# Layer norm scaling on GpSimd, transposes among the first projections, capped filler and two context buffers in an attention and feed-forward kernel on eight cores

**Profile.** The page is one execution under the profiler, slowest core; times in us unless marked ns, Lnnn a source line. Parts: engine busy times, 40 slices in busy tenths (PEclk is TensorE's granted clock), DMA queues, the critical chain, the costliest instruction groups (busy, mean ns, idle before and its releaser), DMA issues.

```text
span 2448.6 us, 47042 instructions; the slowest of 8 cores (2437.7 to 2448.6 us)
## 1 busy us (share of the span) xinstructions
PE 2265.9 (93%) x16533; PEld 1107.7 (45%) x16640; DVE 1017.3 (42%) x2112; ACT 1219.0 (50%) x1442; POOL 90.5 (4%) x173
## 2 busy tenths in 40 slices
PE   2678989999999989999999999999999999999997
PEld 1334445554455545555433444444444444444443
DVE  3666485755847476574742121121212112121211
ACT  2458879898898979899894111011111111111110
POOL 0000101001000000000000000000000000000000
PEclk9789999999999999999999999999999999999999
DMA  6220433003220130000035557474745647474652
GB/s 182 72 83 23 70 68 66 10 10 66 42 45 10 30 57 17 8 13 6 12 79 176 143 147 213 118 234 128 221 144 162 200 121 235 123 228 133 185 143 81
DMA packets 114125, 251.16 MB, mean 103 GB/s; under 512 B 14064, under 2 KB 22384, under 8 KB 111600
## 3 DMA queue, kind: packets, MB, share of 16 engines
q1 hardware_dynamic: 98208, 178.94, 24.8%
q0 software_dynamic: 15696, 69.22, 12.2%
HBM read 250.20 MB, written 44.04 MB: 120 GB/s over the span
## 4 chain that ended last, share of the span: by engine, by line
PE 81%; DVE 6%; ACT 5%; issue 4%; DMA 3%; SPq 0%; DVEq 0%; ACTq 0%; POOL 0%; POOLq 0%
PE CC L470 17%; PE SS L605 17%; PE FF L470 11%; PE SS L628 9%; PE SS L533 8%; PE FF L605 8%; ACT PR L662 5%; PE FF L628 5%; PE SS L617 3%; DMA lnx<-wsc 2%; PE FF L617 2%; DMA VT<-x 1%; DVE nrm L704 1%; PE FF L484 1%; PE CC L594 1%
## 5 line engine op out<-in xcount | busy, mean ns | idle before, releaser
L662 ACT ACTIVATE PR<-SS 128x1024 bf16<-128x1024 f32 (+1 forms) x1088 | 1013.1, 1002 | 163.2 <-PE SS L533 156.4
L470 PE MATMUL CC<-PR,VT 64*128 64x512 bf16 (+3 forms) x4608 | 625.8, 362 | 35.0 <-DVE nrm L704 25.4
L533 PE MATMUL SS<-QK 64*128 64x512 bf16 (+3 forms) x2304 | 425.6, 363 | 60.6 <-ACT PR L662 37.1
L605 PE MATMUL SS<-xnT,lnx 128*128 128x512 bf16 x2008 | 452.3, 379 | 6.4 <-DMA lnx<-wsc 4.3
L470 PEld LDWEIGHTS CC<-PR,VT 64*128 64x128 bf16 x4608 | 224.9, 94 | 259.6 <-issue 177.8
L470 PE MATMUL FF<-xnT,wqk 64*128 64x512 bf16 x2048 | 312.5, 383 | 7.3 <-DVE xnT L732 4.9
L605 PEld LDWEIGHTS SS<-xnT,lnx 128*128 128x128 bf16 x2048 | 199.2, 98 | 242.5 <-issue 6.5
L672 ACT ACTIVATE PR<-SS 128x512 bf16<-128x512 f32 x128 | 76.4, 597 | 368.7 <-PE SS L605 368.7
L533 PEld LDWEIGHTS SS<-QK 64*128 64x128 bf16 x2304 | 134.7, 94 | 261.7 <-issue 205.3
L605 PE MATMUL FF<-xnT,lnx 128*128 128x512 bf16 x998 | 229.6, 379 | 1.5 <-issue 0.2
L830 DVE TENSOR_TENSOR QK<-PR,SS 128x512 bf16<-128x512 bf16 x128 | 88.0, 688 | 339.9 <-PE SS L605 339.9
(11 more groups left out here) (68 smaller groups left out, 1339.6 us busy)
## 6 DMA issues: line engine op xcount, KB each, us to landing
lnx<-wsc SPq DMA_DIRECT2D x576, 256.0 KB, 2.7
wsc<-wf_l POOLq DMA_DIRECT2D x72, 256.0 KB, 4.0
VT<-x POOLq DMA_DIRECT2D x32, 512.0 KB, 10.4
out<-VT POOLq DMA_DIRECT2D x32, 512.0 KB, 4.6
lnx<-x SPq DMA_DIRECT2D x17, 512.0 KB, 4.2
ctx_d<-cbs SPq DMA_DIRECT2D x64, 128.0 KB, 1.9
VT<-x SPq DMA_DIRECT2D x15, 512.0 KB, 5.5
wqk<-ctx_d POOLq DMA_DIRECT2D x4, 1024.0 KB, 14.7
```

What stands on the lines that cost most here:

```text
L470: return pe.matmul(out, w[r], x[r], start=start, stop=stop, skip_group_check=True, tile_position=(64 * h, 0))
L533: mm = pe.matmul(Sl[(s + 1) % 2][:, h * 512 + off:h * 512 + off + w], Ks[g % 2][64 * h:64 * h + 64, j * 128:(j + 1) * 128], q[64 * h:64 * ...
L605: mm = pe.matmul(b, W[n % NW][:, d * 128:(d + 1) * 128], xnT3[:, d, t * 512:(t + 1) * 512], start=(d == 0), stop=(d == NDC - 1), skip_grou ...
L662: act.activation(P3[s % 8][:, :, 0:w], Sl3[s % 2][:, :, 0:w], AF.Exp, scale=0.125).then_inc(s_exp, 1)
```

**Old kernel.**

| | before |
|---|---|
| time, median of 3 (lowest to highest) | 2450.08 us (2449.96 to 2452.89) |
| profiled execution, its own time | 2450.33 us |
| span of its slowest core, granted TensorE clock (mean of that core) | 2448.6 us, 0.984 |
| TensorE busy, share of the span | 2265.9 us, 93% |
| ScalarE | 1219.0 us, 50% |
| VectorE | 1017.3 us, 42% |
| GpSimd | 90.5 us, 4% |

**Task.**

```python
def _layernorm(x, axis=-1, eps=1e-5):
    m = jnp.mean(x, axis=axis, keepdims=True)
    v = jnp.var(x, axis=axis, keepdims=True)
    return (x - m) / jnp.sqrt(v + eps)
...
    # x: (8, 4096, 1024); 16 heads of 64; hidden size 3072
    x = L0_attn_x
    xn = _layernorm(x, axis=-1)
    s = _L0_attn_ref(xn, ...)        # q, k, v = xn @ W.T + b; rotary q, k; causal softmax(q k / 8) v; @ Wo.T + bo
    g = _silu(_L0_ffn_ref(xn, ...))  # (silu(xn @ wg.T) * (xn @ wu.T)) @ wd.T, int32 weights / 127
    x = x + s * g
    return x
```

**Change tried.**

- The scaling of a row tile moves from ScalarE (`scale * x + bias`) to GpSimd (`(x - mean) * scale`). The small VectorE operation that made the bias goes. Statistics, logarithm and exponential are now made for two row tiles at a time, and stand 1 to 3 slots ahead of the transposes for the first 8 row tiles, and 2 to 6 slots ahead afterwards (before: 2 to 8).
- In the order of the filler the transposes of the next token block stand between the value projections of this one, for all blocks.
- `_place` gives a step no further filler unit once its TensorE work has reached an estimated 1,060 ns, unless the unit is due.
- `UA` and `UB` have two buffers each, so a context eviction waits for the normalisation of the group before the last. The queries have 8 buffers, one for each token block, instead of 10; the value bias is kept in two parts of 256 columns; rotary tables are loaded block by block.
- GpSimd's DMA issues (weights for the projections, conversion of the feed-forward weights) are placed by slot: one conversion every 12 slots from slot 100 on.

```diff
@@ _order
-        f = [("T", 0, 0, 0), ("T", 0, 0, 1),
-             ("P", 0, 0, 0), ("T", 0, 1, 0), ("V", 0, 0, 0), ("T", 0, 1, 1), ("V", 0, 0, 1),
-             ("P", 0, 1, 0), ("V", 0, 1, 0), ("V", 0, 1, 1)]
-        for tt in range(2, nIT):
-            f += [("T", 0, tt, 0), ("T", 0, tt, 1),
-                  ("P", 0, tt, 0), ("V", 0, tt, 0), ("V", 0, tt, 1)]
+        f = [("T", 0, 0, 0), ("T", 0, 0, 1)]
+        for tt in range(nIT):
+            f += [("P", 0, tt, 0)]
+            for half in range(2):
+                f += [("V", 0, tt, half)] + ([("T", 0, tt + 1, half)] if tt + 1 < nIT else [])
@@ _place
+        room = 1060
...
-            while n < len(self.fill) and acc > 0 and early[n] <= s and (ended < s - (2 if s > 45 else 1) or s < due[n] + 2 < 45 and self.fill[n][0] != "T"):
+            left = room - pe.get(s, 0)
+            while n < len(self.fill) and acc > 0 and early[n] <= s and (left > 0 or s >= due[n]) and (ended < s - (2 if s > 45 else 1) or s < due[n] + 2 < 45 and self.fill[n][0] != "T"):
                 acc -= cost[self.fill[n][0]] / 16
+                left -= cost[self.fill[n][0]] / 16
@@ _vector_jobs
-            arrive.append((s + 1, 1, G, "N", ends.get(G + 1, 1 << 30) - 1))
+            arrive.append((s + 1, 1, G, "N", ends.get(G + 2, 1 << 30) - 1))
...
+        self.stats_at, self.rstd_at, self.xnorm_at = {}, {}, {}
         for rt, s in self.t_slot.items():
-            fixed[s - 8] = fixed.get(s - 8, 0) + 1600
-            fixed[s - 4] = fixed.get(s - 4, 0) + 150
+            if rt % 2 == 0:
+                a, b, c = (3, 2, 1) if rt < 8 else (6, 3, 2)
+                self.stats_at.setdefault(s - a, []).append(rt)
+                self.rstd_at.setdefault(s - b, []).append(rt)
+                self.xnorm_at.setdefault(s - c, []).append(rt)
+                fixed[s - a] = fixed.get(s - a, 0) + 3200
@@ buffers
-        QK = sb("QK", [128, 10 * 512 + 2 * S], BF16)
+        QK = sb("QK", [128, 8 * 512 + 2 * S], BF16)
-        nrm = sb("nrm", [128, 4 * 1024], BF16)
+        nrm = sb("nrm", [128, 6 * 1024], BF16)
-        bvb = sb("bvb", [128, D], F32)
+        bvb = sb("bvb", [128, 512], F32)
-        UA, UB, TD, RB = [nrm[:, i * 1024:(i + 1) * 1024].bitcast(F32) for i in range(4)]
+        TD, RB = [nrm[:, i * 1024:(i + 1) * 1024].bitcast(F32) for i in range(2)]
+        UA, UB = [[nrm[:, i * 1024:(i + 1) * 1024].bitcast(F32) for i in (k, k + 1)] for k in (2, 4)]
@@ gpsimd
-                pool.wait_ge(s_exp, 4)
-                pool.dma_start(out=wq_s[1], in_=wq_l[1]).then_inc(s_wq[1], 16)
...
-                conv = list(range(NWT))
-                for g in range(NG):
-                    for w in conv[12 * g:12 * g + 12]:
...
+                for s in SLOTS:
+                    for r0 in plan.xnorm_at.get(s, []):
+                        pool.wait_ge(s_rstd, r0 // 2 + 1)
+                        for rt in range(r0, r0 + 2):
+                            if rt >= 3:
+                                pool.wait_ge(s_fill, 2 * plan.at["T", 0, (rt - 3) // 4, (rt - 3) % 4 // 2] + (rt - 3) % 2 + 1)
+                            pool.tensor_scalar(xnb[rt % 3], xl[rt % 6], lnag[:, 2 * rt:2 * rt + 1], lnsc[:, rt:rt + 1],
+                                               ALU.subtract, ALU.mult).then_inc(s_xnb, 1)
+                    if s == 20:
+                        pool.dma_start(out=wq_s[1], in_=wq_l[1]).then_inc(s_wq[1], 16)
...
+                    if s >= 100 and s % 12 == 0 and converted < NWT:
+                        if converted > 0:
+                            pool.wait_ge(s_conv, 16 * converted)
+                        pool.dma_start(out=wsc[converted], in_=wf_l[converted]).then_inc(s_conv, 16)
+                        converted += 1
@@ sync
+                def load_tables(tt):
+                    cols = slice(tt * 512, tt * 512 + 512)
+                    sp.dma_start(out=ctab[:, cols], in_=ctab_d[:, cols]).then_inc(s_tab[tt], 16)
+                    sp.dma_start(out=stab[:, cols], in_=stab_d[:, cols]).then_inc(s_tab[tt], 16)
...
                 for s in SLOTS:
+                    for r0 in plan.xnorm_at.get(s, []):
+                        for rt in range(r0 + 6, r0 + 8):
+                            if rt < nRT:
+                                load_x(rt)
@@ scalar
-                    for rt in rt_at.get(s + 5, []):
-                        q = rt
-                        act.wait_ge(s_aggr, rt + 1)
...
-                        act.activation(xnb[rt % 3], xl[rt % 6], AF.Identity, bias=lnbi[:, rt:rt + 1],
-                                       scale=lnsc[:, rt:rt + 1]).then_inc(s_xnb, 1)
+                    for rt in plan.rstd_at.get(s, []):
+                        act.wait_ge(s_aggr, rt + 2)
+                        act.activation(lnlg[:, rt:rt + 2], lnag3[:, rt:rt + 2, 1], AF.Ln, bias=epsv).then_inc(s_lnl, 1)
+                        act.wait_ge(s_lnl, rt // 2 + 1)
+                        act.activation(lnsc[:, rt:rt + 2], lnlg[:, rt:rt + 2], AF.Exp, scale=-0.5).then_inc(s_rstd, 1)
@@ vector
                 def context_evict(G):
-                    if G > 0:
-                        dve.wait_ge(s_cn, 2 * G)
-                    for h, u in ((0, UA), (1, UB)):
-                        dve.wait_ge(s_ctx, 2 * plan.group_end[G])
-                        dve.tensor_copy(u, C[h]).then_inc(s_cev, 1)
+                    if G > 1:
+                        dve.wait_ge(s_cn, 2 * G - 2)
+                    dve.wait_ge(s_ctx, 2 * plan.group_end[G])
+                    dve.tensor_copy(UA[G % 2], C[0]).then_inc(s_cev, 1)
+                    dve.tensor_copy(UB[G % 2], C[1]).then_inc(s_cev, 1)
...
                     dve.wait_ge(s_rec, G + 1)
+                    if G > 0:
+                        dve.wait_ge(s_cn, 2 * G)
                     dve.transpose(RB3, rden.unsqueeze(2).broadcast_to([128, 16, 32])).then_inc(s_rb, 1)
...
-                        G = plan.group_index(g, tt)
-                        dst = Qs[G % 10]
+                        dst = Qs[tt]
+                        if g > 0:
+                            dve.wait_ge(s_qk, 2 * (plan.first[g - 1, tt] + 4 * tt + 3))
...
-                for s in SLOTS:
-                    for rt in rt_at.get(s + 4, []):
-                        ln_shift(rt)
+                for s in SLOTS:
                     for n in plan.fill_done.get(s, []):
...
                         fill_evict(n)
-                    for rt in rt_at.get(s + 8, []):
-                        ln_stats(rt)
                     for _ in range(plan.jobs_ops.get(s, 0)):
                         next(job)
+                    for rt in plan.stats_at.get(s, []):
+                        ln_stats(rt)
+                        ln_stats(rt + 1)
```

More of the change, by code:

```diff
@@ L287, in build_program @@
         ctab, stab = tabs[:, 0:S], tabs[:, S:2 * S]
-        Qs = [QK[:, i * 512:(i + 1) * 512] for i in range(10)]
-        Ks = [QK[:, 5120 + i * S:5120 + (i + 1) * S] for i in range(2)]
+        Qs = [QK[:, i * 512:(i + 1) * 512] for i in range(8)]
+        Ks = [QK[:, 4096 + i * S:4096 + (i + 1) * S] for i in range(2)]
         Vs = [VT[:, i * nJT * 192:(i + 1) * nJT * 192] for i in range(3)]
@@ L321, in build_program @@
         tpb = [c.bitcast(BF16) for c in C]
-        s_id, s_tab, s_tab2 = sem("s_id"), sem("s_tab"), sem("s_tab2")
+        s_id, s_tab = sem("s_id"), [sem(f"s_tab{i}") for i in range(nIT)]
+        s_bv = [sem("s_bv0"), sem("s_bv1")]
         s_small, s_one = sem("s_small"), sem("s_one")
@@ L328, in build_program @@
         s_bn, s_aggr, s_lnl, s_rstd = sem("s_bn"), sem("s_aggr"), sem("s_lnl"), sem("s_rstd")
-        s_nmr, s_xnb = sem("s_nmr"), sem("s_xnb")
+        s_xnb = sem("s_xnb")
         s_fhalf, s_fill, s_fev = sem("s_fhalf"), sem("s_fill"), sem("s_fev")
@@ L347, in build_program @@
         xnT3 = xnT.rearrange("p (a s) -> p a s", a=NDC, s=S)
+        lnag3 = lnag.rearrange("p (r c) -> p r c", r=nRT, c=2)
         V4 = [v.rearrange("p (t b c) -> p t b c", t=nJT, b=3, c=64) for v in Vs]
@@ L367, in _ @@
                 pool.memset(V4[1][:, :, 1, :], 1.0).then_inc(s_one, 1)
-                pool.wait_ge(s_exp, 4)
-                pool.dma_start(out=wq_s[1], in_=wq_l[1]).then_inc(s_wq[1], 16)
-                pool.dma_start(out=wk_s[1], in_=wk_l[1]).then_inc(s_wk[1], 16)
-                pool.wait_ge(s_xnb, nRT)
-                pool.memset(V4[2][:, :, 1, :], 1.0).then_inc(s_one, 1)
-                conv = list(range(NWT))
-                for g in range(NG):
-                    for w in conv[12 * g:12 * g + 12]:
[L376 to L385, removed]
@@ new lines, in _ @@
+                converted = 0
+                for s in SLOTS:
[8 more added lines that the diff above has]
+                        pool.dma_start(out=wq_s[1], in_=wq_l[1]).then_inc(s_wq[1], 16)
+                        pool.dma_start(out=wk_s[1], in_=wk_l[1]).then_inc(s_wk[1], 16)
+                    for n in plan.fill_done.get(s - 3, []):
+                        kind, g, tt, half = plan.fill[n]
```

(59 more changed lines are left out.)

27 lines of the change are left out of this document (4 added, 23 removed).

**Outcome.** The kernel now needs 0.7% more time.

The changed kernel takes 2468.9 us, 1.007 times the 2451.5 us of the kernel before in the same runs (95% interval 1.005 to 1.009): 17 us slower. All times here are medians over a kernel's fast executions; in the others the cores of a die run at a lower clock, whatever the kernel.

A forecast was written before the change was run, and what follows sets the result against it. The feed-forward half, with TensorE busy 1175 of 1208 us, was taken as unchanged, so gains lay in the first 1240 us. 11 + 4 + 14 + 2 = 31 us off 2450 gave 2419 us, between 2400 and 2444.

The forecast's parts named there:

- a gain of 2 us: From 200 us on: the cap spreads filler over more steps, taking 2 of TensorE's 25.4 us of waits for exponentials.
- The start, 11 us: At the start: a pair's scaling needs only its own statistics, so the first projection starts near 34, about 11 us less.
- 4 us more up to 200 us: From 60 to 200 us: ScalarE loses its scalings and VectorE the bias operations, despite more latency before transposes; 4 us less.
- The guess for GpSimd's scaling: At the start: 2 us for each tile, twice what GpSimd's memset pays for as many elements.
- The context copies, 14 us: From 200 us on: with two buffers copies no longer wait for the normalisation before; 14 of 24.9 us saved.
- The other side: GpSimd needs 3 us or more a tile, slows VectorE; 12 later pairs cost 36 us, start gains nothing: 2472 us; slower 0.10.

**Why the prediction of 2419 us was wrong.**

The forecast was a gain of 31 us, and the measurement is a loss of 17 us (2468.9 against 2451.5 us).

**The main cause is the cap on filler.** The cap gives a step no further filler (transposes and projections between attention's steps) once its TensorE work reaches an estimated 1,060 ns. With the cap alone taken out the kernel takes 2454.2 us, 1.0013 times the time of before (1.0002 to 1.0023): 14.7 of the 17.4 us. The prediction counted the cap as a gain of 2 us, arguing that filler spread over more steps leaves TensorE fewer waits for exponentials. Those waits did not fall: from step 136 to the last (1087), where no tile is scaled, they are 17.4 us with the cap, 13.8 us without it and 15.7 us in the kernel before. And moving filler also moves what VectorE does behind it, which the sum left out. With the cap TensorE waits 24.0 us for context copies and 8.7 us for VectorE's masking of exponentials there, without it 19.0 and 5.9 us. In one case that can be read line by line, eight rotary operations stand ahead of a copy with the cap and behind it without (waits of 2.94 and 0.36 us); two other such copies wait as long without the cap. In the first group of heads the cap holds transposes back as well: the last pair stands in slot 86, in slot 76 without the cap and in slot 80 before. From step 36 to step 105 the kernel takes 119.5 us with the cap and 107.9 us without, though it comes to step 36 4.7 us later without it. That the cap costs is shown by the run; that every piece of the cost has the form of that one copy is not.

**The start, 11 us and 4 us more up to 200 us: right for the 11, wrong for the rest.** The first projection began at 34.65 us (forecast near 34, before 45.24), since a pair of tiles is scaled as soon as its own statistics are there. The first step's exponential came 7.3 us and that of step 36 (178 us in the kernel before) 10.8 us earlier, but by step 49, at 200.65 us in the kernel before, the lead was down to 4.9 us instead of 15. That the 34 was met is in part luck. The guess for GpSimd's scaling was 2 us, from its memset, and it takes 3.8 us, so the first four tiles took it 15.1 us without a break, from 16.52 to 31.59 us. A memset reads nothing, so it was no measure.

**The time after 200 us was taken as free of scaling: wrong.** The sum treated the stretch from 200 us on as waits for copies and exponentials only, since those were the rows before. The transposes of the first group of heads go on until about 264 us. From step 36 to step 105 the changed kernel takes 119.5 us and the kernel before 98.2 us (118.3 and 95.7 us on the median of the eight cores), and all that the start had won is lost there: 20.4 us of TensorE's waits are for scaled tiles. Without the cap these waits are still 13.6 us and the stretch 107.9 us, so this loss is only in part the cap's. The timeline says where the delay comes from. For the last pair of tiles the chain looks like this (changed kernel, timeline):

```profile
251.48 0.76 DVE L768 TENSOR_TENSOR VT<-FF,bvb 128x256 bf16<-128x256 f32 x2 [4.06 <-PE FF L506]
252.15 0.68 DVE L815 BATCH_NORM_STATS2 lnst<-lnx 128x6 f32<-128x512 f32 x1
...
255.71 0.20 ACT L680 ACTIVATE lnsc<-lnlg 128x2 f32<-128x2 f32 x1
...
256.15 7.71 POOL L385 TENSOR_SCALAR lnx<-lnx,lnag,lnsc 128x1024 bf16<-128x1024 f32 x2 [12.24 <-ACT lnsc L680]
...
260.07 1.01 PE L520 MATMUL FF<-id_s,lnx 128*128 128x128 bf16 x8 [6.21 <-POOL lnx L385]
```

VectorE begins the statistics only after it has evicted a value projection for which it waited 4.06 us, ScalarE's exponential ends at 255.91, GpSimd, which had been idle for 12.24 us, takes 3.8 us, and TensorE has waited 6.21 us when the first tile is there. GpSimd is busy for 41.4 us of this stretch of 119.5; it is started late.

**The engine is not the cause by itself.** In the kernel before, with statistics 8 slots and logarithm 5 slots ahead, the scaling on GpSimd costs nothing: its two executions took 2445.6 and 2457.3 us (the kernel before 2451.5), the same stretch of steps 95.6 us, with 3.2 us of waits for scaled tiles. In the changed kernel statistics, logarithm and scaling stand only 6, 3 and 2 slots ahead. There a longer lead of 8, 5 and 4 slots brings 6.9 us (2462.0 us), and ScalarE in place of GpSimd 7.9 us (2461.0 us); most waits for GpSimd then turn into waits for ScalarE. These gains overlap with each other and with the cap's, which also moves the transposes, so they are not to be added up.

**The clock made the waits dearer.** From step 36 to 105 TensorE is busy 91.1 us for 796 matmuls at a mean granted clock of 0.80. The kernel before is busy 83.5 us for 818 at 0.93, and with the scaling on GpSimd in the old plan it is 78.4 us for 818 at 1.00. So of the 21.3 us lost in that stretch at least 7.6 us are slower matmuls (91.1 less 83.5), and the rest is idle time. In the changed kernel the clock stands at its lower level, 1.2 GHz, for 48 us of the stretch, in the kernel before for 14 us. One such piece, from 256.2 to 263.0 us, follows the start of the wait of 6.21 us shown above. With the longer lead the waits for scaled tiles fall from 20.4 to 9.3 us and the mean clock rises to 0.89; that the waits bring the clock down is the reading of these rows, not shown by itself. The prediction had no term for the clock.

**The context copies, 14 us: the cause was read rightly, the gain did not come.** The prediction took it that a finished context is copied late because the previous one has to be normalised first, and that a second buffer saves 14 of the 24.9 us. TensorE waited 24.9 us in 11 waits before and 24.0 us in 11 after. Before, multiplications of the earlier normalisation (`cbs`) run on VectorE during 10 of the 11 waits, right ahead of the copy or one operation from it. The longest:

```profile
317.15 0.68 DVE L722 TENSOR_TENSOR cbs<-nrm 64x512 bf16<-64x512 f32 x1 [0.17 <-DVE nrm L717]
317.87 0.69 DVE L724 TENSOR_TENSOR cbs<-nrm 64x512 bf16<-64x512 f32 x1
318.60 0.69 DVE L767 STREAM_SHUFFLE rsc<-rsc 128x512 bf16<-128x512 bf16 x1
319.20 1.28 DVE L704 COPY nrm<-CC 128x512 f32<-128x512 f32 x2
320.62 1.09 PE L470 MATMUL CC<-PR,VT 64*128 64x512 bf16 x8 [3.82 <-DVE nrm L704]
```

and the same context in the changed kernel, where the second multiplication has moved behind the copies:

```profile
328.75 0.68 DVE L747 TENSOR_TENSOR cbs<-nrm 64x512 bf16<-64x512 f32 x1 [0.17 <-DVE nrm L742]
329.36 0.68 DVE L724 COPY nrm<-CC 128x512 f32<-128x512 f32 x1
329.96 0.67 DVE L725 COPY nrm<-CC 128x512 f32<-128x512 f32 x1
330.66 0.69 DVE L749 TENSOR_TENSOR cbs<-nrm 64x512 bf16<-64x512 f32 x1
330.78 1.44 PE L506 MATMUL CC<-PR,VT 64*128 64x512 bf16 x8 [2.22 <-DVE nrm L725]
```

What the buffer does is seen against the changed kernel with the eviction put back on one buffer. At the first context of each pair of heads from the second pair on, seven times, TensorE waits 22.9 us with one buffer and 14.6 us with two: 8.3 us won. But VectorE still does the first part of the normalisation ahead of the copy, though it no longer has to, and the two copies take 1.3 us themselves. And the work does not vanish from VectorE: with two buffers three other copies stand behind rotary operations and cost 8.6 us, and the waits for masks grow from 5.2 to 8.7 us. With one buffer the kernel took 2463.5 us, 5.4 us less than with two; with the cap taken out, the second buffer made no difference to the whole (2454.2 us with two, 2455.1 us with one).

**The other side was priced well, with the wrong mechanism.** The rival named was GpSimd at 3 us or more for a tile, 3 us of waiting for each of 12 later pairs (36 us), no gain at the start, 14 us won at the copies, and 2472 us. GpSimd took 3.8 us, the later tiles held TensorE for 26.6 us in all, and the time was 3 us from that. That it came so near is luck: the start did gain, the copies did not, the cap's cost was not in it, and in the kernel before a scaling of 3.8 us costs nothing. A chance of 0.10 was too small for a rival whose only premise, the duration of one unmeasured operation, had nothing in the rows against it.

What stays open: how the kernel would do with a longer lead, no cap and one buffer together, and what the cap alone would do to the kernel before; neither was run. The fewer buffers for queries, the rotary tables loaded block by block and the new places of GpSimd's DMA issues were never taken back by themselves.

**What to carry to other kernels.**

A cap or a spreading rule for filler moves not only TensorE's work but everything that other engines do behind it in program order; read the waits that end on those engines (copies, masks) before and after, not only how evenly the filler lies. An engine that is three times slower for an operation is harmless if its input is ready early and expensive if the whole chain in front of it is cut to a few steps, so look at how long the slow engine is idle before each use, and for what. A second buffer only lets work move: before counting its gain, look for where the engine will do that work instead, and for what waits there. Here 8.3 us were won at some copies, and about as much was lost at others.

**What the runs showed of the hardware.**

- GpSimd's subtract and multiply by a value for each partition, 128x1024 from f32 to bf16, takes 3.78 us in the median of 32 cases (3.77 to 4.25 us), against 1.23 us on ScalarE. The Trainium skill (GPSIMD Engine Reference, section 4.1, Engine selection) says that operations with one input run at roughly line rate there; this operation, with one tensor and two values for each partition, took 3.7 ns for an element of a partition, where VectorE's statistics take 1.3 ns (0.68 us for 512). So it is not the line rate here, and the measurement decides.
- Beside GpSimd's scaling some VectorE operations get slower, and only some. The group of rotary multiplications up to 260 us before, and up to 270 us after (busy us, mean ns | idle before):

```profile
L771 DVE TENSOR_TENSOR QK<-rsc,tabs 128x512 bf16<-128x512 bf16 x14 | 5.8, 415 | 0.0
```

```profile
L796 DVE TENSOR_TENSOR QK<-rsc,tabs 128x512 bf16<-128x512 bf16 x14 | 7.4, 527 | 0.0
```

  The mean hides that it is a matter of single instructions. In the changed kernel 40 VectorE multiplications and additions with two tensors in SBUF overlap a scaling, and 35 of them take their usual time. The other five start 0.18 to 0.65 us after a scaling begins and take 0.7 to 0.9 us longer, 4.0 us in all; one of them, started at 50.23 us, took 1.28 us instead of 0.42. It is the same on all eight cores. The statistics (675 ns before and after) and other operations with one tensor did not change. The Trainium skill (GPSIMD Engine Reference, section 1, Specifications) says that GpSimd shares its SBUF interfaces with VectorE and contends with instructions that have two SBUF inputs or run in a two-port mode. The trace agrees in that only operations with two such inputs became slower; most of them did not.
